# Expert tiles read twice, and turned on VectorE in 32x32 blocks instead of on TensorE

## The chip, the core and the metric

The kernel runs on one core of a Trainium2 chip. The metric is the device time in microseconds. The core has five engines that work side by side and wait for each other by semaphores: TensorE (PE, matrix products), VectorE (DVE), ScalarE (ACT), GpSimd (POOL) and SyncE (SP, which here only issues DMAs).

## The reference, cut to what matters

A graph layer with a rotation, a mixing layer and a mixture of experts over N = 6250 rows of D = 256 numbers. Only the last part is touched:

```python
xn = (x - mu) * rsqrt(var + EPS) * gamma + beta
logits = xn @ Wr + br
top_vals, top_idx = top_k(logits, 2)              # each row goes to 2 of 8 experts
w = softmax(top_vals)
for e in range(8):
    h = gelu(xn @ W1[e] + b1[e])                  # 256 -> 512
    y += (h @ W2[e] + b2[e]) * w_full[..., e]     # 512 -> 256
```

## The kernel before

The kernel first does the graph and mixing parts, all rows together (up to about 380 us). Of each row it then writes the normed values, its token number, mean, deviation and two gates (262 numbers, 1048 bytes) into `send_d`, a table in DRAM in which the rows are sorted by expert: POOL scatters them with indirect DMAs (`send_row`, L896), the rows for their first expert before the expert stage, those for the second expert during its first pairs of tiles.

The expert stage works through 106 tiles of 128 rows, each of one expert, in pairs (buffers b = 0 and 1). The engines' order for tile numbers is written out by hand:

- SP (`load_tile`, L617 to L619; `reload_tiles`, L621 to L626): waits until the tile that had the buffer has been turned (`xmT_psum`) and its row numbers used (`u_done`), reads the place of tile i+2 from a table into a register and issues one DMA of 128 x 262 numbers. In the first eight pairs it also writes a region of padding rows (`pad_region`, L605 to L607).
- PE (`moe_step`): turns tile i+2 into columns by two transposes into PSUM (`turn_x`, L2583 to L2589), then the first product of tile i+1 (L2597, 16 instructions), then the second product of tile i (L2607, 8 instructions).
- ACT: `moe_in` (L1245 to L1250) moves the turned tile from PSUM to `xmT` with the scale gamma and the shift beta, one number per partition and half; then the gelus of tile i+1 (L1261).
- DVE: copies the expert's W1 to `w1c` (`expert_columns`, L2112), takes the token numbers (L2094) and rebuilds the row (L2106, L2107, which tells `u_done`), and adds up results: L2117 in the first half of the tiles (about 395 to 625 us), L2124 to L2137 in the second.
- POOL: `send_back` (L909) scatters the results; in the second half `fetch_first` (L918) gathers each row's first result.

W1 and W2 of all experts are loaded into SBUF long before (L583, L584), one expert after another, W1 with its 256 input features laid on the partitions as two halves of 128.

## Time and profile before

| | us |
|---|---|
| median of 3 runs | 832.96 (830.98 to 834.35) |
| the profiled execution, its own time | 831.75 |
| span of the profiled execution | 829.9 |
| busy: PE / DVE / ACT / POOL | 664.6 / 507.8 / 435.9 / 405.1 |
| mean granted TensorE clock | 0.904 of full speed |

The profile is one execution. A busy PE is one that has instructions in it; the row of 40 slices shows PE at nine tenths or more in nearly the whole last half, where the expert stage lies. The chain that ended last is 59% PE.

### The profile page before, as it was taken

Reading aid. Unit: us, or ns where it says so; the run is one execution under the profiler, and the core shown is the slowest. Engines: PE = TensorE matmul, PEld = TensorE weight load, DVE = VectorE, ACT = ScalarE, POOL = GpSimd, SP = SyncE. Lnnn points to the kernel's source line nnn. Section 1 sums busy time; section 2 is a strip of 40 time slices with the busy share of each in tenths; the row PEclk is TensorE's granted clock in tenths of the full one; section 3 lists DMA queues with packets and bytes.
Section 4 is the critical chain, followed back from the end, with each engine's and each line's share of the span. In section 5 each row is a group of like instructions: output and inputs, shape, how many; then the busy total and the mean of one; then the engine's idle time right before and its main releaser. Section 6 shows DMA issues by size and latency. Waiting matters only on the chain.

```text
span 829.9 us, 18085 instructions
## 1 busy us (share of the span) xinstructions
PE 664.6 (80%) x4055; PEld 559.7 (67%) x4056; DVE 507.8 (61%) x1933; ACT 435.9 (53%) x1218; POOL 405.1 (49%) x493
## 2 busy tenths in 40 slices
PE   6577997275448896722989898989997999999996
PEld 4355674253247664512978787879997999999995
DVE  5998484268967686762344334434444777777774
ACT  6367662237504176652554445456664666666653
POOL 7674247415503135661356555653234666656554
PEclk8789899595569999965999999999998999999999
DMA  7820015203640044533233333322222333323331
GB/s 208 209 77 8 12 13 134 22 15 126 199 130 1 2 153 152 169 142 112 85 116 123 97 103 95 110 89 70 68 67 72 97 103 104 104 95 103 101 97 60
DMA packets 60749, 79.72 MB, mean 96 GB/s; under 512 B 15719, under 2 KB 49381, under 8 KB 60319
## 3 DMA queue, kind: packets, MB, share of 16 engines
q1 hardware_dynamic: 45145, 43.27, 17.8%
q0 software_dynamic: 14976, 35.38, 13.2%
q10 hardware_dynamic: 576, 0.54, 0.2%
q14 instruction: 40, 0.33, 0.1%
q8 instruction: 12, 0.20, 0.1%
HBM read 47.53 MB, written 33.13 MB: 97 GB/s over the span
## 4 chain that ended last, share of the span: by engine, by line
PE 59%; DVE 18%; issue 9%; another core or an unknown queue 4%; ACT 3%; DMA 2%; SPq 1%; ACTq 1%; POOL 1%; DVEq 1%; POOLq 0%
PE banks L2597 21%; PE banks L2607 21%; PE banks L2225 4%; PE banks L2204 3%; PE banks L2588 3%; PE banks L2549 2%; DVE R L1993 1%; DVE R L1737 1%; DVE topi L2019 1%; DVE R L1299 1%; DVE R L1752 1%; ACT R L978 1%; PE banks L2413 1%; DMA R<-in_x_dram 1%
## 5 line engine op out<-in xcount | busy, mean ns | idle before, releaser
L2607 PE MATMUL banks<-R 128*128 x848 | 203.5, 383 | 15.6 <-ACT R L1261 15.6
L2597 PE MATMUL banks<-R 128*128 128x128 f32 x1696 | 213.2, 279 | 2.5 <-issue 1.2
L1261 ACT ACTIVATE R<-banks,b1c 128x128 f32<-128x128 f32 x424 | 142.1, 368 | 124.4 <-PE banks L2597 83.4
L2597 PEld LDWEIGHTS banks<-R 128*128 128x128 f32 x1696 | 202.6, 195 | 3.9 <-ACT R L1248 1.9
L2607 PEld LDWEIGHTS banks<-R 128*128 128x128 f32 x848 | 154.4, 192 | 36.1 <-issue 19.2
L896 POOL DMA_INDIRECT send_d<-R,slot_all x98 | 95.8, 978 | 58.8 <-issue 37.7
L909 POOL DMA_INDIRECT first_d<-R,dest_now x54 | 63.2, 1170 | 120.1 <-DVE R L2117 108.7
L2112 DVE COPY R<-R 128x1024 f32 x106 | 74.3, 701 | 76.3 <-issue 48.4
L1248 ACT ACTIVATE R<-banks,bet_c,gam_c 128x128 f32<-128x128 f32 x212 | 85.6, 457 | 65.4 <-PE banks L2588 58.6
L909 POOL DMA_INDIRECT out_dram<-R,dest_now x52 | 64.0, 1230 | 33.6 <-issue 26.4
L918 POOL DMA_INDIRECT R<-first_d,get_now x52 | 53.9, 1036 | 50.9 <-DVE get_now L2094 28.2
L2225 PE MATMUL banks<-R 128*128 128x256 f32 (+1 forms) x196 | 55.0, 443 | 23.8 <-ACT R L1016 10.8
L2117 DVE TENSOR_TENSOR R<-banks,R 128x256 f32<-128x256 f32 x54 | 22.9, 425 | 78.3 <-PE banks L2607 41.2
L2225 PEld LDWEIGHTS banks<-R 128*128 128x128 f32 (+1 forms) x196 | 43.3, 226 | 32.9 <-ACT R L1016 13.6
L2549 PE MATMUL banks<-comb,R 128*128 128x274 f32 (+1 forms) x196 | 53.5, 402 | 0.0
L2588 PE MATMUL banks<-ident,R 128*128 128x128 f32 x212 | 41.8, 280 | 12.6 <-DMA R<-send_d 10.0
L2204 PE MATMUL banks<-R 128*128 128x512 f32 (+1 forms) x104 | 47.5, 602 | 0.6 <-ACT R L1006 0.6
L2588 PEld LDWEIGHTS banks<-ident,R 128*128 128x128 f32 x212 | 29.8, 144 | 24.9 <-DMA R<-send_d 7.7
L1260 ACT ACTIVATE R<-R 128x256 f32 x106 | 43.9, 414 | 2.7 <-DVE R L2137 2.7
L2106 DVE TENSOR_SCALAR R<-R 128x256 f32<-128x256 f32 x106 | 43.0, 406 | 0.0
L2549 PEld LDWEIGHTS banks<-comb,R 128*128 128x128 f32 (+1 forms) x196 | 34.6, 195 | 9.3 <-issue 0.6
L1218 ACT ACTIVATE R<-R 128x256 f32<-128x256 f32 (+1 forms) x49 | 24.3, 497 | 31.2 <-DVEq L1996 24.3
(543 smaller groups left out, 1002.5 us busy)
## 6 DMA issues: line engine op xcount, KB each, us to landing
R<-send_d SPq DMA_DIRECT2D x106, 131.0 KB
R<-in_L_ffn_W_dram SPq DMA_DIRECT2D x16, 512.0 KB
R<-in_x_dram SPq DMA_DIRECT2D x14, 512.0 KB, 4.5
R<-in_x_dram SPq DMA_DIRECT2D x5, 1024.0 KB, 10.8
send_d<-zrow SPq DMA_DIRECT2D x14, 131.0 KB, 5.1
send_d<-R,slot_all POOLq DMA_INDIRECT x98
erec_d<-R SPq DMA_DIRECT2D x1, 1400.0 KB
rec_d<-R SPq DMA_DIRECT2D x1, 1400.0 KB
```

The lines of the kernel that those rows point to most:

```text
L896: nc.gpsimd.indirect_dma_start(out=send_d, out_offset=bass.IndirectOffsetOnAxis(ap=slot_all[0:r, t, c:c + 1], axis=0), in_=row_all[0:r, t, ...
L909: nc.gpsimd.indirect_dma_start(out=into, out_offset=bass.IndirectOffsetOnAxis(ap=dest_now[b][:, :], axis=0), in_=yb[b], in_offset=None, bo ...
L918: nc.gpsimd.indirect_dma_start(out=firsts[b], out_offset=None, in_=first_d, in_offset=bass.IndirectOffsetOnAxis(ap=get_now[b][:, :], axis= ...
L1248: last = nc.scalar.activation(xmT[b][:, kb * P:(kb + 1) * P], bank[b][:, kb * P:(kb + 1) * P], ACT.Identity, bias=bet_c[:, kb:kb + 1], sca ...
L1261: last = nc.scalar.activation(hT[b][:, c, :], bank[2 + 2 * b + c // 2][:, (c % 2) * P:(c % 2 + 1) * P], ACT.Gelu, bias=b1c[:, bass.ds(e, 1 ...
L2112: nc.vector.tensor_copy(w1c[b].rearrange("p k h -> p (k h)"), w1s[:, bass.ds(e, 1), :, :].rearrange("p a k h -> p (a k h)"))\
L2204: last = mm(bank[2 + db][:, 0:W], wk[:, kb, db * P:(db + 1) * P], xnT[:, kb, bass.ds(tile_at(q) * P, W)], start=(kb == 0), stop=(kb == KB ...
L2225: last = mm(bank[6][:, kb * D:(kb + 1) * D], exT[0:r, t, kb * P:(kb + 1) * P], xng[b][0:r, t, :], start=(t == 0), stop=(t == nt - 1))
L2549: last = mm(into, xnT[:, kb, at:at + r], comb[:, kb, :], start=False, stop=(kb == KB - 1))
L2588: last = tr(bank[b][:, kb * P:(kb + 1) * P], xm[b][:, kb * P:(kb + 1) * P], ident[:, :])
L2597: last = mm(bank[2 + 2 * b + c // 2][:, (c % 2) * P:(c % 2 + 1) * P], w1c[b][:, kb, c * P:(c + 1) * P], xmT[b][:, kb * P:(kb + 1) * P], st ...
L2607: last = mm(bank[6 + b][:, 0:D], hT[b][:, c, :], w2s[:, bass.ds(e, 1), c, :].rearrange("p a h -> p (a h)"), start=(c == 0), stop=(c == H / ...
```

## The change

A tile is now loaded twice. Besides the 128 x 262 load into `xm`, four DMAs bring its 256 features into a new buffer `quads`: DMA g brings features 64g to 64g+63 of all 128 rows to the 32 partitions 32g to 32g+31, partition 32g+j holding rows j, 32+j, 64+j and 96+j, 64 numbers each (pieces of 256 bytes in DRAM). One VectorE instruction (`turn_rows`) then turns the eight 32x32 blocks of each partition group into `xmT`. TensorE's `turn_x` is gone. ACT scales in place, from SBUF to SBUF. As the features now lie on the partitions in another order (feature 64g+32k+i on partition 32g+i, half k), W1 is loaded in four DMAs per expert in that order, and gamma and beta are loaded again in it (eight small DMAs at the start).

```diff
@@ -260,6 +260,7 @@
+        quads = [moe(4, D // 4) for _ in range(2)]
@@ -307,6 +308,8 @@
+        gam_q = sb("gam_q", [P, KB])
+        bet_q = sb("bet_q", [P, KB])
@@ -545,6 +548,9 @@
 
             with nc.allow_non_contiguous_dma(reason="one column of a small vector"):
                 sp.dma_start(b1c[:, :, :].rearrange("p e c -> p (e c)"), b1.rearrange("e (c p) -> p (e c)", p=P)).then_inc(S["b1_loaded"], 16)
+                for dstt, s in ((gam_q, gamma), (bet_q, beta)):
+                    for g in range(4):
+                        sp.dma_start(dstt[32 * g:32 * g + 32, :], s[64 * g:64 * g + 64].rearrange("(k i) -> i k", k=KB)).then_inc(S["b1_loaded"], 16)
 
             sp.wait_ge(S["tables"], 1)
             sp.dma_start(rec_d[NE:NE + 2 * P, :].rearrange("(p l) r -> p (l r)", l=2), padrec[:, :]).then_inc(S["rec_out"], 16)
@@ -579,8 +585,9 @@
             sp.wait_ge(S["edge_dve"], SCALED)
             for e in range(NX):
                 if e:
-                    sp.wait_ge(S["w_loaded"], 32 * e)
-                sp.dma_start(w1s[:, e], W1[e].rearrange("(k p) h -> p k h", p=P)).then_inc(S["w_loaded"], 16)
+                    sp.wait_ge(S["w_loaded"], 16 * 5 * e)
+                for g in range(4):
+                    sp.dma_start(w1s[32 * g:32 * g + 32, e], W1[e, 64 * g:64 * g + 64, :].rearrange("(k i) h -> i k h", k=KB)).then_inc(S["w_loaded"], 16)
                 sp.dma_start(w2s[:, e], W2[e].rearrange("(k p) d -> p k d", p=P)).then_inc(S["w_loaded"], 16)
 
             sp.wait_ge(S["const"], 7)
@@ -616,12 +623,14 @@
 
             def load_tile(i, b):
                 r = sp.value_load(ttab[0:1, 1, bass.ds(i, 1)], min_val=0, max_val=2 * HALF - P)
+                for g in range(4):
+                    sp.dma_start(quads[b][32 * g:32 * g + 32, :, :], send_d[bass.ds(r, P), 64 * g:64 * g + 64].rearrange("(c j) f -> j c f", c=4)).then_inc(S[f"quads{b}"], 16)
                 sp.dma_start(xm[b], send_d[bass.ds(r, P), :]).then_inc(S[f"xm{b}"], 16)
 
             def reload_tiles(done):
                 for b in range(2):
 
-                    sp.wait_ge(S["xmT_psum"], done * 2 + (b + 1))
+                    sp.wait_ge(S["turned"], done * 2 + (b + 1))
                     sp.wait_ge(S["u_done"], done * 2 + (b + 1))
                     load_tile(done * 2 + (b + 2), b)
             for b in range(2):
@@ -1243,10 +1252,10 @@
 
 
             def moe_in(i, b):
-                act.wait_ge(S["xmT_psum"], i + 1)
+                act.wait_ge(S["turned"], i + 1)
                 for kb in range(KB):
-                    last = nc.scalar.activation(xmT[b][:, kb * P:(kb + 1) * P], bank[b][:, kb * P:(kb + 1) * P], ACT.Identity,
-                                                bias=bet_c[:, kb:kb + 1], scale=gam_c[:, kb:kb + 1])
+                    last = nc.scalar.activation(xmT[b][:, kb * P:(kb + 1) * P], xmT[b][:, kb * P:(kb + 1) * P], ACT.Identity,
+                                                bias=bet_q[:, kb:kb + 1], scale=gam_q[:, kb:kb + 1])
                 last.then_inc(S["xmT_done"], 1)
 
             def moe_gelu(i, b):
@@ -1269,7 +1278,7 @@
-            act.wait_ge(S["b1_loaded"], 16)
+            act.wait_ge(S["b1_loaded"], 16 * 9)
@@ -2083,7 +2092,7 @@
-            dve.wait_ge(S["w_loaded"], 16 * 2 * NX)
+            dve.wait_ge(S["w_loaded"], 16 * 5 * NX)
@@ -2105,6 +2114,11 @@
                 dve.wait_ge(S[f"xm{b}"], uses * 16 + 16)
                 TS(rebuilt[b], xm[b][:, 0:D], xm[b][:, DEV:DEV + 1], xm[b][:, MEAN:MEAN + 1], ALU.mult, ALU.add)
                 nc.vector.tensor_copy(gates[b][:, :], xm[b][:, GATE:GATE + 2]).then_inc(S["u_done"], 1)
+
+            def turn_rows(i, b, uses):
+                dve.wait_ge(S[f"quads{b}"], (uses + 1) * (16 * 4))
+                at_least(dve, S["h_psum"], (i - 1) * 2)
+                nc.vector.transpose(xmT[b].rearrange("p (k c j) -> p c k j", k=KB, c=4), quads[b].rearrange("p c (k i) -> p c k i", k=KB)).then_inc(S["turned"], 1)
 
             def expert_columns(i, b):
                 e = expert_of(i)
@@ -2138,6 +2152,7 @@
 
             def ahead(i, b, k):
                 const = isinstance(i, int)
+                turn_rows(i + 2, b, (i + 2) // 2 if const else k + 1)
                 destinations(i + 2, b, (i + 2) // 2 if const else k + 1)
                 expert_columns(i + 2, b)
@@ -2164,6 +2179,7 @@
+                    turn_rows(k * 2 + (b + 2), b, k + 1)
@@ -2576,17 +2592,10 @@
                 last = tr(bank[4][0:1, c * P:(c + 1) * P], entry[:, c:c + 1], ident[:, :])
             last.then_inc(S["entry_psum"], 1)
             pe.wait_ge(S["tiles_ready"], 1)
-            pe.wait_ge(S["w_loaded"], 16 * 2 * NX)
+            pe.wait_ge(S["w_loaded"], 16 * 5 * NX)
 
             def expert_of(i):
                 return pe.value_load(ttab[0:1, 0, bass.ds(i, 1)], min_val=0, max_val=NX - 1)
-
-            def turn_x(i, b, uses):
-                pe.wait_ge(S[f"xm{b}"], uses * 16 + 16)
-                at_least(pe, S["xmT_done"], i - 1)
-                for kb in range(KB):
-                    last = tr(bank[b][:, kb * P:(kb + 1) * P], xm[b][:, kb * P:(kb + 1) * P], ident[:, :])
-                last.then_inc(S["xmT_psum"], 1)
 
             def first_product(i, b):
                 pe.wait_ge(S["xmT_done"], i + 1)
@@ -2611,8 +2620,6 @@
-                if left > 2:
-                    turn_x(i + 2, b, (i + 2) // 2 if const else k + 1)
```

The order of the instructions on SP, in the first loop over pairs, for one tile of the first buffer. `R` is the region in which the tile buffers lie, `ttab` the table of tiles, ISA a register instruction. Before:

```order
L618 ISA [waits s_u_done,s_xmT_psum]
L618 TENSOR_LOAD ttab
L618 ISA x2
L619 ISA
L619 DMA R<-send_d 128x262
L624 REGISTER_ALU
```

and now:

```order
L625 ISA [waits s_u_done,s_turned]
L625 TENSOR_LOAD ttab
L625 ISA x2
L627 ISA
L627 DMA R<-send_d 32x4x64
L627 ISA
L627 DMA R<-send_d 32x4x64
L627 ISA
L627 DMA R<-send_d 32x4x64
L627 ISA
L627 DMA R<-send_d 32x4x64
L628 DMA R<-send_d 128x262
```

The one DMA became five, and the old one is the last of them; four register instructions stand between them.

The order on DVE, in the loop over the second half of the tiles, for the second buffer. `R<-R 128x1024` is the copy of W1, `s_first1` tells of the gathered first results. Before:

```order
L2089 ISA
L2089 TENSOR_LOAD ttab
L2089 ISA x2
L413 REGISTER_ALU
L2112 ISA [waits s_h_psum]
L2112 COPY R<-R 128x1024
L2124 SCALAR_TENSOR_TENSOR R<-R,gates 128x256 [waits s_first1,s_y_done,s_u_done]
```

and now:

```order
L416 REGISTER_ALU [waits s_quads1]
L2121 STREAM_TRANSPOSE R<-R 128x4x2x32 [waits s_h_psum]
L2098 ISA
L2098 TENSOR_LOAD ttab
L2098 ISA x2
L2126 ISA [waits s_h_psum]
L2126 COPY R<-R 128x1024
L2138 SCALAR_TENSOR_TENSOR R<-R,gates 128x256 [waits s_first1,s_y_done,s_u_done]
```

The transpose stands ahead of the reading of the expert's number and the copy, and with it a wait for the four loads.

## Rows read from the trace of the kernel before

**Rows 1.** Page, part 3: q1 holds SP's DMAs.

```profile
q1 hardware_dynamic: 45145, 43.27, 17.8%
```

**Rows 2.** Busy time by window of the expert stage, us (x instructions), clock, DMA share.

```profile
400.00:555.00 155.00, 136.39 (x898) 123.13 (x898) 60.99 (x206) 77.17 (x245) 90.00 (x84) 0.99 0.33 105
555.00:625.00 70.00, 70.00 (x491) 65.29 (x490) 32.64 (x111) 44.72 (x134) 20.76 (x19) 1.00 0.23 69
640.00:815.00 175.00, 174.20 (x1211) 162.01 (x1210) 125.04 (x410) 106.89 (x324) 105.02 (x93) 1.00 0.32 101
```

**Rows 3.** Chain of waits from 640 us: start, us, what.

```profile
645.20 0.22 PE banks L2588 x2
645.42 1.79 PE banks L2597 x16
647.20 1.73 PE banks L2607 x8
648.93 0.22 PE banks L2588 x2
```

**Rows 4.** Timeline from 436 us: start, us, engine, line, what [idle before].

```profile
438.44 1.49 POOL L909 DMA_INDIRECT first_d<-R,dest_now  x1 [0.30 <-issue]
...
440.24 0.97 POOL L896 DMA_INDIRECT send_d<-R,slot_all  x1 [0.30 <-issue]
...
441.27 0.63 ACT L1261 ACTIVATE R<-banks,b1c 128x128 f32<-128x128 f32 x2 [3.82 <-remote]
```

**Rows 5.** Chain of waits from 376 us: SP's padding writes.

```profile
378.33 0.72 SPq L606
...
381.22 0.49 SPq L606
...
381.74 0.15 SPq L606
...
382.15 0.33 SPq L607
...
382.53 0.27 SPq L606
...
383.24 2.27 DMA send_d<-zrow
```

**Rows 6.** Timeline from 372 us: the last scatter, the first tile.

```profile
377.78 0.96 POOL L896 DMA_INDIRECT send_d<-R,slot_all  x1 [0.30 <-issue]
...
386.35 6.67 SPq L619 DMA_DIRECT2D R<-send_d  x4
...
388.57 0.69 PE L2588 MATMUL banks<-ident,R 128*128 128x128 f32 x2 [6.28 <-DMA R<-send_d]
```

**Rows 7.** Line 624 in window 555:625: ns min/median/max of one.

```profile
L624 SPq ALU_OP  x9: 37/37/37, 560.3 to 619.4; - x9
```

**Rows 8.** The same line in window 640:815.

```profile
L624 SPq ALU_OP  x23: 3/586/601, 640.2 to 806.8; - x23
```

**Rows 9.** Timeline of DVE from 719.9 us.

```profile
719.99 0.48 DVE L2137 SCALAR_TENSOR_TENSOR R<-banks,wsecond,R 128x256 f32<-128x256 f32 x1 [0.42 <-PE banks L2607]
721.24 0.69 DVE L2112 COPY R<-R 128x1024 f32 x1 [0.77 <-issue]
...
723.21 0.16 DVE L2107 COPY gates<-R 128x2 f32<-128x2 f32 x1
...
723.80 0.48 DVE L2137 SCALAR_TENSOR_TENSOR R<-banks,wsecond,R 128x256 f32<-128x256 f32 x1
724.72 0.72 DVE L2112 COPY R<-R 128x1024 f32 x1 [0.44 <-PE banks L2597]
```

**Rows 10.** Waits of SP in window 0:400: us in total, times, longest.

```profile
SPq L555 <- POOLq L753: 17.8, 1, 17.8
...
SPq L593 <- DVEq L1812: 7.7, 1, 7.7
```

**Rows 11.** Page, part 5: the transposes.

```profile
L2588 PE MATMUL banks<-ident,R 128*128 128x128 f32 x212 | 41.8, 280 | 12.6 <-DMA R<-send_d 10.0
```

More of the change, by code:

```diff
@@ L388, in gnn_layer @@
                   "w_loaded bias_loaded ends_ready pads0 pads1 zeros_out entry_ready entry_psum tiles_ready top_sent next_sent gates_ok xt0 xt1 xm0 xm1 dest_ready back_own "
-                  "xmT_psum xmT_done w1_own b1_loaded h_psum hT_done y_psum y_done ysc0 ysc1 "
+                  "quads0 quads1 turned xmT_done w1_own b1_loaded h_psum hT_done y_psum y_done ysc0 ysc1 "
                   "first0 first1 mixed u_done t_done wexp_need wexp_done "
```

## The prediction

> **What bounds the kernel now.** I read the page first, then the windows, then the chain of waits, and last the rows of SP. In the expert stage each tile takes 26 instructions of PE (2 transposes, 16 and 8 products), so the windows give the time of a tile [rows 2]: from 400 to 555 us 898 / 26 = 34.5 tiles at 4.49 us, from 555 to 625 us 18.9 tiles at 3.71 us, from 640 to 815 us 46.6 tiles at 3.76 us. The reader is to see that PE is busy without a gap in the second and third window, and lacks 18.6 us of 155 in the first. The chain names only PE there: 0.22 us for the transposes, 1.79 and 1.73 us for the products, 3.73 us for a tile [rows 3]. That the transposes are busy for 41.8 us in all [rows 11] is no measure of what they cost, since PE overlaps them with what follows; the chain's 0.22 us is. In the first window POOL scatters rows beside the results, and ACT sits idle for 3.82 us before a gelu, until POOL's burst is over (it ends at 441.21) [rows 4]; so there the period is set by POOL's burst and not by PE alone.
>
> **What it removes.** 0.22 us of PE per tile. Where PE is the bound, a tile could take 3.52 us: 18.9 + 46.6 = 65.5 tiles x 0.22 = -14.4 us. In the first window 34.5 x 0.22 = -7.6 us if the whole pair moves with PE, and 0 if POOL's burst holds the period; I take 0, as the burst is what ends the wait in rows 4.
>
> **What it adds on DVE.** One transpose of 128x256. No row has one; the nearest, another DVE instruction over 128x256, takes 0.48 us, the copy of four times as much 0.69 us [rows 9]. I take 0.48, with 0.3 and 0.9 as the ends. In the second half of the tiles DVE now waits 0.77 and 0.44 us ahead of the copy of W1, for its own register steps [rows 9], and the transpose stands ahead of these steps, which can run beside it; then it costs some 0.1 us. From L2137 to L2137 is 3.81 us without a wait at its end, and 3.66 us in the next tile with one of about 0.41 at its end. So DVE needs 3.53 us per tile and would need 3.6: less than now, more than the 3.52 of PE. If nothing hides it, 4.0 us: (4.0 - 3.76) x 46.6 = +11 us, which is part of the high end. Behind the waiting transpose stand the copy of W1 and the results of the tile before, and for these PE waits.
>
> **What it adds on SP.** A load of one DMA takes 1.09 us when SP is undisturbed (382.15 to 383.24), of which 0.38 is the DMA (382.15 to 382.53) [rows 5]. The other 0.71 is the table read, checks and address steps; about 0.14 I take for the address, which is computed anew ahead of each of the four new DMAs. So a load becomes 0.57 + 4 x 0.52 + 0.38 = 3.03 us, with its wait and a share of the loop's branch 3.2 us per tile. That alone is less than the 3.7 us of a tile.
>
> But SP doesn't run undisturbed. Beside POOL's indirect DMAs the steps from 378.33 to 381.22 took 2.89 us, and the same steps from 381.74 to 382.53 took 0.79 us: 3.7 times as long, and this lasted 2.5 us beyond the end of POOL's last scatter (377.78 + 0.96) [rows 5, 6]. In the quiet window one register step of SP is 37 ns [rows 7], in the late one, where POOL is busy for 105 of 175 us [rows 2], the same step is 586 ns [rows 8]. Now this is harmless, since SP has one DMA per tile and waits for DVE the rest of the time. With 21 steps per load instead of 9 it isn't.
>
> Late window: at the least the 0.3 to 0.55 us of disturbance grow with the steps, to 0.7 us or more: 3.9 us. At the most SP does in POOL's 2.25 us per tile (105 / 46.6) only 2.25 / 3.7 = 0.6 us of its work and loses 1.65 us: 4.85 us. I take 1.2 us, 4.4 us per tile: (4.4 - 3.76) x 46.6 = +30 us. Ends: 3.52 us, -11 us; and 4.85 us, +51 us.
>
> First window, per pair: two loads and, in the first eight pairs, a padding write: 2 x 3.2 + 1.1 + 0.2 = 7.7 us, later 6.6 us, against a pair of 8.98 us in which POOL is busy for 90 / 155 x 8.98 = 5.2 us. At 3.7 times the time SP loses 3.8 us of these: 11.5 and 10.4 us, some 7 x 2.5 + 9 x 1.4 = +30 us. At the other end it fits, and the -7.6 us remain. I take +15, as SP waits for DVE for a part of the burst and loses nothing then.
>
> Middle window: POOL has one scatter per tile and the step is quiet [rows 7]. Here the loop through the buffer counts. From `u_done` to the issue of the fourth piece 0.05 + 0.57 + 3 x 0.52 + 0.14 = 2.3 us, from an issue to the use of the data 2.2 us (386.35 to 388.57) [rows 6], from the start of the transpose to `u_done` about 2.9 us (as from the end of L2137 at 720.47 to 723.37) [rows 9]: 7.4 us for two tiles, 3.7 us for one, as now. I take 0, with -4 and +4 as the ends. At the stage's start nothing covers the loads: the first tile's pieces are issued 1.6 us later, the second's load starts 2.1 us later: +3 us.
>
> **The other parts.** The eight small DMAs at the start cost SP under 6 us, ahead of a wait for POOL of 17.8 us; the 24 more DMAs for W1 at 0.37 us are 8.9 us, ahead of a wait for DVE of 7.7 us [rows 10], so at most 1.2 us show, on loads of x that aren't the next bound. 0. ACT reads SBUF instead of PSUM, 0.1 us either way per tile beside an ACT busy for 107 of 175 us [rows 2]. 0.
>
> **The transfers.** q1 took 17.8% of 16 engines' 829.9 us for 45145 packets, 52 ns each [rows 1]. 512 more packets are 1.7 us per engine and tile; now the engines are busy for 0.32 x 3.76 = 1.2 us [rows 2]. 2.9 us is below 4.4. The Trainium skill (DMA: Bandwidth & Descriptors, Specifications) says that under 512 bytes a transfer turns into read-modify-write; the new pieces have 256 bytes, and no row here shows the price of one. If it doubles the packet's time, the sum is that of the third rival below.
>
> **Sum.** Own time of the execution 831.75 + 3 + 15 + 0 + 30 = 880 us; the median of the runs is 1.2 us above that execution: 881 us.
>
> **Rivals.** (1) *SP stays quiet enough.* The disturbance hits one step per load however many there are, as rows 8 (median 586 ns on one step) would also fit; against it speak rows 5, where every step is slow. Then the loop of 3.7 us holds in the middle and late windows (-3 us), the first stays, +3 at the start: 833 us, between 826 and 842. (2) *The loads are hidden and PE's saving shows.* For this the landing of the small pieces and the steps to `u_done` must be 0.4 us shorter in 7.4 than I count: -14.4 + 3, and 0 to -7.6 in the first window: 822 to 814 us, say 819. For it speaks that PE is the only name in the chain now [rows 3]; against it that the loop has no slack left. It decides which of the two is longer, 3.52 us or the loop. (3) *The transfer engines become the bound.* At 104 ns per small packet 3.35 us are added to the 1.2, 0.85 and 1.5 us that the engines are busy per tile in the late, middle and first window: 4.55, 4.2 and 4.85 us: +37, +9, +12, +3: 894 us. It is the same sign, but with SP waiting rather than late.
>
> **How the numbers follow.** Forecast 0.57, rival 1 0.20, rival 2 0.15, rival 3 0.08. What a measurement can tell from no change is 0.5%, 829 to 837 us. Faster: rival 2 and a fifth of rival 1, 0.19. Same: half of rival 1, 0.10. Slower: the rest, 0.71. The forecast's own range is 850 to 905 us. The range, 824 to 905 us, leaves out most of rival 2 and the top of rival 3 and of the bounds, together about 0.2. If the slower feeding of PE also lowers its granted clock (0.99 and 1.00 now [rows 2]), the time is above the range.
>
> **What would show it.** Right: in the late window a tile takes 4.2 to 4.6 us, PE is idle before L2597 or DVE before its transpose for a DMA that landed late, and SP's issues of one load stretch over more than 3.5 us, while in the middle window a tile stays at 3.6 to 3.8 us. Wrong: a tile at 3.52 us with PE without gaps (rival 2); SP waiting for `u_done` as now and the DMA share above 0.8 (rival 3); DVE without idle time (then the transpose is what I under-priced); a gain in the first window, where I see none.

## The result, and the profile after

| | before | after |
|---|---|---|
| median, us | 831.36 (828.57 to 834.35, 10 runs) | 878.21 (871.83 to 883.58, 10 runs) |
| ratio | | 1.0559 [1.0523, 1.0595] |
| span of the profiled execution, us | 829.9 | 876.4 |
| busy: PE / DVE / ACT / POOL, us | 664.6 / 507.8 / 435.9 / 405.1 | 663.0 / 551.2 / 435.1 / 394.9 |
| mean granted TensorE clock | 0.904 | 0.895 |

The changed kernel is 5.6% slower, 46.9 us by the medians and 46.5 us by the two spans. The forecast was 881 us.

Where the 46.5 us lie is read from the starts of the second products, one per tile (L2607 before, L2616 after; tile 0 is the first):

| stage | before, us | after, us | difference | forecast |
|---|---|---|---|---|
| up to tile 0 | 396.4 | 402.2 | +5.8 | +3 |
| tiles 0 to 33, POOL also scatters rows | 146.6 | 164.4 | +17.8 | +15 |
| tiles 33 to 53, the quiet middle | 77.6 | 78.2 | +0.6 | 0 |
| tiles 53 to 104, the second half | 199.2 | 222.6 | +23.4 | +30 |
| behind the last | 10.1 | 9.0 | -1.1 | 0 |

The windows of the profile after, cut at those stages (the columns are those of [rows 2]):

```profile
402.00:566.00 164.00, 129.42 (x791) 114.00 (x790) 70.97 (x231) 75.88 (x231) 79.50 (x77) 0.95 0.44 120
600.00:628.00 28.00, 28.00 (x194) 26.35 (x193) 18.09 (x56) 17.66 (x56) 7.77 (x9) 1.00 0.44 109
666.00:866.00 200.00, 175.74 (x1115) 151.36 (x1114) 147.02 (x467) 105.79 (x327) 101.19 (x94) 0.99 0.45 119
```

A tile now has 24 instructions of PE. In the middle window PE has no gap and a tile takes 3.5 us, 0.22 less than before: there the change does what it removes. In the late one PE lacks 24 us of 200, and 1115 / 24 = 46.5 tiles take 4.30 us each, against 3.76. The transfer engines are busy for 0.45 of the time, and the granted clock stays at 0.99, so neither explains the gap. In the first window the granted clock is 0.95, against 0.99 before: TensorE's clock was at its lower level (1.2 GHz) for 17 of the 164 us, and for 3.4 of 155 before. What that adds to the stage wasn't parted from the rest; PE is busy there for 129 of 164 us.

Parts 3, 4 and 5 of the page after: SP's queue, the chain that ended last by engine, and the new instruction.

```profile
q1 hardware_dynamic: 107225, 57.20, 25.5%
...
SPq 24%; issue 23%; DVE 20%; PE 18%; another core or an unknown queue 4%; DMA 4%; DVEq 3%; ACT 3%; POOL 1%; ACTq 0%; POOLq 0%
...
L2121 DVE STREAM_TRANSPOSE R<-R 128x256 f32<-128x256 f32 x106 | 47.1, 444 | 83.4 <-DMA R<-send_d 68.1
```

Before, the chain was 59% PE and 1% SP. Now SP's issuing (SPq) is its largest part with 24%, and DVE sits idle for 68.1 us ahead of its transposes because a load has not landed (17.5 us of these lie between 666 and 866 us).

What SP waits for in the second half, engine and line, releaser, us in total, times, longest: the kernel before (640 to 815 us), then the one after (666 to 866 us).

```profile
SPq L625 <- DVE gates L2107: 57.6, 24, 4.2
```

```profile
SPq L634 <- DVE gates L2116: 1.0, 3, 0.6
```

SP had time to spare and now has none. The view finds the releaser of only some of the waits (24 for 45 loads before); by the gaps in SP's own records ahead of the waiting instruction SP stood still for 88.9 of the 175 us before, half of the time, and for 3.1 of the 200 us after. The reader is to see that the engine which sets the pace has changed: not because SP waits for something new, but because it hardly waits at all. In the first window it is the same: by the gaps, SP stood still for 45.3 of the 143 us up to 543 us before and for 2.6 of 164 us after, where a load takes 3.95 us. One piece of the chain of waits of after, from 703.5 us (start, us, what), shows the steps of one load, the place where [rows 3] had PE alone:

```profile
703.57 0.14 SPq L625
703.74 0.16 SPq L625
703.90 0.05 issue
703.95 0.36 SPq L625
704.36 0.72 SPq L627
705.12 0.70 SPq L627
705.89 0.29 SPq L627
706.36 0.34 SPq L627
706.79 0.38 SPq L628
```

And the steps of L627 by kind (duration in ns, minimum, median, maximum), in the quiet middle window of after:

```profile
L627 SPq MOVE R<-send_d x32: 29/29/587, 600.0 to 627.5; - x32
L627 SPq DMA_DIRECT2D R<-send_d x32: 15/317/542, 600.1 to 627.6; - x32
L627 SPq FUSED_REGOPS  x32: 37/37/37, 600.4 to 628.0; - x32
```

and in the late one:

```profile
L627 SPq FUSED_REGOPS  x183: 3/26/725, 665.3 to 860.2; - x183
L627 SPq MOVE R<-send_d x183: 3/23/722, 666.0 to 860.2; - x183
L627 SPq DMA_DIRECT2D R<-send_d x183: 3/276/732, 666.8 to 860.3; - x183
```

These answer to [rows 7, 8]. FUSED_REGOPS, a register step of 37 ns without exception in the one, takes up to 725 ns in the other. The medians hardly differ: it is single steps that are held for about 0.72 us, not all of them that are slower. In the 45 loads of the late window 49 steps, each load having 17 of them, took over 0.6 us; between 600 and 628 us none did. Over whole loads (from the reading of the tile's place to the end of the last issue, mean over the stretch) the trace gives 3.13 us in the middle (566 to 628 us) and 3.76 us in the late window; before, 1.26 and 1.14 us.

### The profile page after: what moved, and what is told of

It reads as the page before. It is cut to its first block, busy times and chain, and to the rows that moved or that the text cites. A ratio compares the mean times of both kernels' runs of the same rounds, so it can differ in the third digit from the quotient of the medians.

```text
span 876.4 us, 18912 instructions
## 1 busy us (share of the span) xinstructions
PE 663.0 (76%) x3843; PEld 543.1 (62%) x3844; DVE 551.2 (63%) x2039; ACT 435.1 (50%) x1218; POOL 394.9 (45%) x493
## 4 chain that ended last, share of the span: by engine, by line
SPq 24%; issue 23%; DVE 20%; PE 18%; another core or an unknown queue 4%; DMA 4%; DVEq 3%; ACT 3%; POOL 1%; ACTq 0%; POOLq 0%
SPq L627 14%; SPq L625 5%; PE banks L2241 4%; PE banks L2220 3%; SPq L628 3%; DMA R<-send_d 2%; PE banks L2606 2%; PE banks L2565 2%; PE banks L2616 2%; DVEq L2098 2%; DVE R L1746 1%; DVE R L2002 1%; DVE R L2138 1%; DMA R<-in_x_dram 1%
## 5 line engine op out<-in xcount | busy, mean ns | idle before, releaser
L2606 PE MATMUL banks<-R 128*128 128x128 f32 x1696 | 222.1, 286 | 74.6 <-issue 32.9
L2606 PEld LDWEIGHTS banks<-R 128*128 128x128 f32 x1696 | 208.2, 198 | 104.8 <-issue 78.0
L2616 PE MATMUL banks<-R 128*128 x848 | 204.6, 385 | 5.6 <-ACT R L1270 5.6
L1257 ACT ACTIVATE R<-R,bet_q,gam_q 128x128 f32<-128x128 f32 x212 | 93.0, 486 | 217.4 <-DVE R L2121 119.1
L2616 PEld LDWEIGHTS banks<-R 128*128 128x128 f32 x848 | 156.2, 194 | 24.0 <-issue 6.5
L1270 ACT ACTIVATE R<-banks,b1c 128x128 f32<-128x128 f32 x424 | 134.1, 368 | 19.3 <-PE banks L2606 11.5
L905 POOL DMA_INDIRECT send_d<-R,slot_all x98 | 100.0, 1021 | 59.0 <-issue 40.0
L918 POOL DMA_INDIRECT first_d<-R,dest_now x54 | 54.3, 1005 | 143.7 <-DVE R L2131 128.6
L2121 DVE STREAM_TRANSPOSE R<-R 128x256 f32<-128x256 f32 x106 | 47.1, 444 | 83.4 <-DMA R<-send_d 68.1
L918 POOL DMA_INDIRECT out_dram<-R,dest_now x52 | 58.8, 1130 | 27.4 <-issue 19.5
L987 ACT ACTIVATE R<-R,nmr,rstd 128x256 f32<-128x256 f32 (+1 forms) x49 | 25.5, 593 | 32.8 <-remote 22.0
L2565 PEld LDWEIGHTS banks<-comb,R 128*128 128x128 f32 (+1 forms) x196 | 35.5, 200 | 10.1 <-issue 0.8
L807 POOL DMA_INDIRECT R<-erec_d,R x33 | 33.7, 1021 | 11.5 <-issue 9.4
```

The lines of the kernel that those rows point to most:

```text
L905: nc.gpsimd.indirect_dma_start(out=send_d, out_offset=bass.IndirectOffsetOnAxis(ap=slot_all[0:r, t, c:c + 1], axis=0), in_=row_all[0:r, t, ...
L918: nc.gpsimd.indirect_dma_start(out=into, out_offset=bass.IndirectOffsetOnAxis(ap=dest_now[b][:, :], axis=0), in_=yb[b], in_offset=None, bo ...
L1257: last = nc.scalar.activation(xmT[b][:, kb * P:(kb + 1) * P], xmT[b][:, kb * P:(kb + 1) * P], ACT.Identity, bias=bet_q[:, kb:kb + 1], scal ...
L1270: last = nc.scalar.activation(hT[b][:, c, :], bank[2 + 2 * b + c // 2][:, (c % 2) * P:(c % 2 + 1) * P], ACT.Gelu, bias=b1c[:, bass.ds(e, 1 ...
L2565: last = mm(into, xnT[:, kb, at:at + r], comb[:, kb, :], start=False, stop=(kb == KB - 1))
L2606: last = mm(bank[2 + 2 * b + c // 2][:, (c % 2) * P:(c % 2 + 1) * P], w1c[b][:, kb, c * P:(c + 1) * P], xmT[b][:, kb * P:(kb + 1) * P], st ...
```

## The experiments

Three groups of four kernels, each group on one chip with runs of the kernel before beside it. "Late tile" is the mean time of a tile between the 65th and the 95th second product of the profiled execution; 3.73 us in the kernel before, 4.25 us after. "SP's load" is the mean from the reading of the place to the last issue in the second half. It counts how long SP works on a load, not whether it then has to wait. "SP waits" is the share of the late window that lies in the gaps ahead of its waiting instruction; it is 0.51 in the kernel before.

| | change | ratio to before | late tile, us | SP's load, us | SP waits |
|---|---|---|---|---|---|
| e1 | before, four unused pieces on SP | 1.0772 [1.0691, 1.0853] | 4.28 | 3.22 | 0.20 |
| e2 | after, two pieces on SP, two on ACT | 1.0151 [1.0077, 1.0224] | 3.62 | 3.03 | 0.08 |
| e10 | after, three on SP, one on ACT | 1.0332 [1.0264, 1.0401] | 3.95 | 3.53 | 0.02 |
| after | four on SP | 1.0559 [1.0523, 1.0595] | 4.25 | 3.76 | 0.02 |
| e11 | after, all four on ACT | 1.0809 [1.0749, 1.0869] | 4.29 | 1.15 | 0.62 |
| e3 | after, one DMA, 512 x 256 bytes | 0.9901 [0.9858, 0.9945] | 3.62 | 1.97 | 0.36 |
| e8 | after, one DMA, 128 x 1024 bytes | 0.9883 [0.9791, 0.9976] | 3.62 | 1.93 | 0.37 |
| e4 | after, no gathers by POOL | 1.0250 [1.0182, 1.0317] | 3.70 | 3.11 | 0.07 |
| e5 | before, an unused transpose on DVE | 1.0003 [0.9975, 1.0031] | 3.73 | 1.16 | 0.52 |
| e6 | before, no turning on PE | 0.9854 [0.9775, 0.9933] | 3.54 | 1.35 | 0.40 |
| e7 | after, one DMA, rows turned rightly | 1.0562 [1.0499, 1.0624] | 4.36 | 3.07 | 0.21 |
| e9 | e3 with e7's transpose | 0.9881 [0.9825, 0.9936] | 3.62 | 2.01 | 0.31 |
| e12 | after, W1 in one DMA per expert | 1.0555 [1.0479, 1.0631] | 4.23 | 3.80 | 0.02 |

In e3, e4, e6, e8, e9 and e12 other numbers reach the products than in the reference, so these six price a part of the work and are no candidates for use.

### Whose price is it: the pieces, the turning, or both (e1 to e4)

The theory was the forecast's: SP's steps, held up beside POOL's indirect DMAs. Against it stood the packets and bytes, the work of DVE, and SP's own DMAs.

**e1.** The kernel before, with the four pieces ahead of the 128 x 262 load, which TensorE's turning still uses, and a wait of DVE for the pieces ahead of L2106, so that the loads of one buffer don't meet. In `load_tile`:

```
+ for g in range(4):
+     sp.dma_start(quads[b][32*g:32*g+32, :, :], ...)      # as in the change; nobody reads quads
  sp.dma_start(xm[b], send_d[bass.ds(r, P), :])
```

> The kernel before, tiles still turned on TensorE, plus the four piece loads per tile on SP into a buffer that nobody reads (DVE only waits for them ahead of L2106, so that loads of one buffer don't meet). Theory 1 (SP's issue work is the price): SP has the same 21 steps per load as in the changed kernel, so a tile of the late window takes some 4.2 us instead of 3.73, and the first window is as long as in the changed kernel: 870 to 880 us, though 0.22 us of PE are back. Theory 2 (the price lies in the new chain load, DVE transpose, ACT, PE, or in DVE's work): the pieces are off the path here and the time stays at 831 to 838 us.

Measured: 1.0772 (889.74 us against 822.82), a late tile of 4.28 us. That is more than the changed kernel loses and more than was expected, and the trace (of an execution of 895.7 us, the longest of the four) shows that it is lost in another way. SP's load takes 3.22 us, hardly more than in the quiet window, and SP waits for DVE (660 to 820 us):

```profile
SPq L628 <- DVE gates L2111: 33.3, 27, 6.6
```

The chain of waits of e1 shows the path (start, us, what):

```profile
706.37 0.09 DVE gates L2111
...
707.33 0.32 SPq L621
...
708.95 0.71 SPq L621
...
709.77 2.27 DMA R<-send_d
...
712.17 0.43 PE banks L2592 x2
```

The load that PE's transposes need is now the last of five, so from `u_done` (L2111) to the transposes it takes 5.7 us. The loop through the buffer sets this tile, not an SP without a pause, and tiles 33 to 53, where POOL is quiet, took 90.3 us against 77.6 before and 78.2 in the changed kernel. That the late tile comes out within 0.03 us of the changed kernel's is a coincidence. e1 shows that four more issues ahead of the load can cost this much without any new work on DVE or ACT; it doesn't show that they cost it in the same way. That is left to e2 to e4.

**e2.** The changed kernel; SP issues pieces 0 and 1, ACT pieces 2 and 3, behind its scaling of the tile that had the buffer:

```
+ def pieces(i, b):                      # ACT, right behind moe_in of tile i - 2
+     r = act.value_load(ttab[0:1, 1, bass.ds(i, 1)], ...)
+     for g in range(2, 4):
+         act.dma_start(quads[b][32*g:32*g+32, :, :], ...)
```

> The changed kernel with two of the four piece loads of a tile issued by ACT, behind the scaling of the tile that had the buffer; SP keeps two and the 128x262 load. Theory 1 (SP's issue work): a load on SP falls to some 2.2 us undisturbed and 3.2 us disturbed, less than 3.52 us, so PE binds the late window at 3.52 to 3.6 us per tile: 815 to 835 us. Theory 2 (the bytes and packets of the small pieces): the same packets fly, the time stays at 870 to 880 us. Rival within theory 1: ACT, which now has 2.3 us of work per tile, gets 1.6 us of issue steps more, and 3.9 us per tile would be its own bound: 845 to 850 us.

Measured: 832.33 us against 822.82, ratio 1.0151, a late tile of 3.62 us. With the same DMAs, packets and bytes the late loss is gone, so it isn't in the transfers. What is left is not in the late tiles: tiles 0 to 33 took 151.8 us in its trace, against 146.6 before, and tiles 33 to 53 took 80.6 against 77.6 (the two traces are from different chips). ACT also got SP's waits for the end of the scatters in this run, whose price wasn't measured.

**e3.** The changed kernel with one DMA for the four:

```
- for g in range(4):
-     sp.dma_start(quads[b][32*g:32*g+32, :, :], ...)
+ sp.dma_start(quads[b], send_d[bass.ds(r, P), 0:260].rearrange("p (c f) -> p c f", c=4)[:, :, 0:64])
```

> The changed kernel with the four piece loads replaced by one DMA of 512 pieces of 256 bytes to all 128 partitions (the numbers land in another order, so the expert stage computes something else). Theory 1 (number of DMAs that SP issues): a load takes 1.6 us of SP; the late window is bound by PE at 3.52 us per tile: 832 - 46 x 0.22 - 19 x 0.22 + 2 = 820 us, 812 to 825. Theory 2 (packets of 256 bytes): their number and size are the same as in the changed kernel, so the time stays at 870 to 880 us.

Measured: 816.94 us against 822.82, ratio 0.9901. It is 1% faster than the kernel before, with all 256 byte pieces of the change still there. Its second half and what SP waits for in it:

```profile
640.00:805.00 165.00, 163.97 (x1089) 146.61 (x1088) 141.65 (x455) 102.65 (x318) 103.98 (x91) 1.00 0.47 138
```

```profile
SPq L633 <- DVE gates L2115: 55.2, 40, 2.6
```

PE is busy again for 164 of 165 us, and SP again waits for DVE for a third of the time (0.36 by the gaps). POOL is as busy as before and the DMA share even higher than in after (0.47 and 0.45). DVE's transpose and ACT's scaling in place are done as in the changed kernel here, at a tile shorter than before: so the late loss comes neither from them nor from the packets, but from the number of issues on SP.

**e4.** The changed kernel, and POOL's `fetch_first` in the second half reduced to its semaphore:

```
- nc.gpsimd.indirect_dma_start(out=firsts[b], ..., in_=first_d, ...)
+ pool.sem_inc(S[f"first{b}"], 16)
```

> The changed kernel without POOL's gathers of the first results in the second half of the tiles (their buffers hold zeros; the scatters stay). Theory 1 with POOL's indirect DMAs as the cause of SP's slow steps: POOL is busy half as long in the late window, SP's load falls from 4.25 us to 3.6 or 3.7 us, the first window stays: 878 - 46 x 0.6 = 850 us, 845 to 858. Rival (SP is slowed by its own DMAs, whatever POOL does): a tile of the late window stays at 4.2 us, 872 to 878 us.

Measured: ratio 1.025, a late tile of 3.70 us with SP's five DMAs all there. The steps of L627 from 660 to 820 us:

```profile
L627 SPq FUSED_REGOPS  x172: 17/37/42, 660.6 to 818.0; - x172
L627 SPq MOVE R<-send_d x172: 6/29/430, 660.7 to 818.1; - x172
L627 SPq DMA_DIRECT2D R<-send_d x172: 14/317/508, 660.7 to 818.2; - x172
```

With one indirect DMA of POOL per tile instead of two, no FUSED_REGOPS exceeds 42 ns, and no step of any kind reaches the 0.72 us that are frequent in after. SP's load falls from 3.76 to 3.11 us, its value in the quiet window (3.13). The tile falls by 0.55 us. So POOL's second DMA per tile is what slows SP; the first one next to nothing. It need not be a gather: in the first window of after all of POOL's 77 DMAs are scatters, 2.3 per tile, and there a load takes 3.95 us. Why an indirect DMA of POOL holds SP's sequencer, by its issuing or by its traffic, isn't shown by any run; e4 took both away.

### DVE's part and PE's part alone (e5, e6)

**e5.** The kernel before, with `nc.vector.transpose(aside[b]..., spare...)` per tile at the place of `turn_rows`, on buffers that nothing else uses.

> The kernel before, with one unused 128 x 4 x 2 x 32 transpose on DVE per tile, of a buffer of zeros, at the place where the changed kernel has turn_rows; nothing waits for it and it waits for nothing. It prices DVE's own part alone. The changed kernel's transposes took 444 ns each. Theory (DVE has room: 107 of 175 us busy in the late window): between no change and +0.1 us in each of the 46.6 late tiles, ratio 0.998 to 1.006. Rival (DVE's order is a part of the late loop, and its 0.44 us show by half): +0.24 us x 46.6 = +11 us, ratio 1.013.

Measured: 1.0003 [0.9975, 1.0031], late tile 3.73 us as before. The transpose itself costs nothing; it took 440 ns.

**e6.** The kernel before, with `turn_x` removed from PE, and in `reload_tiles` and `moe_in`:

```
- sp.wait_ge(S["xmT_psum"], done * 2 + (b + 1))      # in reload_tiles
+ sp.wait_ge(S["xmT_done"], done * 2 + (b + 1))
...
- act.wait_ge(S["xmT_psum"], i + 1)
+ act.wait_ge(S[f"xm{b}"], uses * 16 + 16)
+ at_least(act, S["h_psum"], (i - 1) * 2)
- ... bank[b][:, kb * P:(kb + 1) * P], ACT.Identity,
+ ... xm[b][:, kb * P:(kb + 1) * P], ACT.Identity,
```

> The kernel before without the two transposes on PE per tile: ACT scales the tile as it was loaded, straight from the load's buffer, so the rows enter the products unturned; SP issues one DMA per load as before. It is the upper end of what the change could give. Theory: 0.22 us x 65.5 tiles = -14.4 us in the middle and late windows, nothing in the first, where POOL's bursts hold the period: ratio 0.982 (0.979 to 0.986), a late tile at 3.52 us. Rival: the first window follows too, -22 us, ratio 0.973. Other rival: the loop from the row numbers through SP to the load holds 3.7 us, ratio above 0.995.

Measured: 0.9854 [0.9775, 0.9933], 12 us of 823 (6 to 19 by the interval), late tile 3.54 us. The trace's tiles 0 to 33 took 140.7 us, in e5's (on the same chip, same stage as before) 144.6: a part of the saving may lie in the first window too, which one trace each can't settle. I take this as the most that the change could give; by the two ratios e3 gets two thirds of it, within wide intervals.

### One DMA that turns rightly (e7 to e9)

e3 pointed to a version that beats both kernels, if the one DMA could bring the numbers in the order that the turning needs. With row 4j + c of the tile on partition 32g + j, chunk c, three steps in the source are enough:

**e7.**

```
- for g in range(4):
-     sp.dma_start(quads[b][32*g:32*g+32, :, :], ...)
+ sp.dma_start(quads[b].rearrange("p c f -> p (c f)"),
+              send_d[bass.ds(r, P), 0:D].rearrange("r (g f) -> g r f", g=4))
- nc.vector.transpose(xmT[b].rearrange("p (k c j) -> p c k j", ...), ...)
+ nc.vector.transpose(xmT[b].rearrange("p (k j c) -> p c k j", ...), ...)
```

> The changed kernel with its four piece loads as one DMA of 512 pieces of 256 bytes (row 4j + c of the tile goes to partition 32g + j, chunk c, and the transpose writes its columns 4 numbers apart), so all is computed as in the reference. Theory (the price of the change is the number of SP's steps, which POOL's DMAs make slow): as the run with one DMA and its numbers in another order, ratio to before 0.990 (0.985 to 0.996), a late tile at 3.6 us. Rival: a transpose that writes 16 bytes apart, or a DMA with four passes over the rows, costs more than the plain one: a late tile at 3.8 us or more, ratio above 1.0.

Measured: 869.29 us against 823.04, ratio 1.0562; a late tile of 4.36 us. With two DMAs per load instead of five it is as slow as the changed kernel. SP waits for DVE again (36.0 us from 660 to 850 us), so the number of its steps doesn't set the pace this time. Three things stand out in its trace. The transpose took 637 ns:

```profile
L2120 DVE STREAM_TRANSPOSE R<-R 128x256 f32<-128x256 f32 x106 | 67.5, 637 | 98.7 <-DMA R<-send_d 76.5
```

The issue of the second DMA, the 128 x 262 load, took SP 1.38 us on average, against 0.26 in e3, so that a load of two DMAs takes SP as long as one of five in a quiet window (3.07 us). In e7:

```profile
L627 SPq DMA_DIRECT2D R<-send_d x44: 1068/1410/1759, 660.2 to 847.3; - x44
```

And the transfer is another one. The view of the DMAs, each window in 40 slices, busy tenths of 16 engines and GB/s. First e3, 587 to 591 us, in which the load is issued at 587.6:

```profile
DMA  7420000000000000433999999987400031000000
GB/s 287 164 82 0 0 0 0 0 0 0 0 0 0 0 0 0 28 44 77 200 212 253 313 269 258 296 283 262 147 11 0 0 114 3 1 0 0 0 0 0
```

then e7, 593 to 598 us, a load issued at 589.75 and the next at 593.8:

```profile
DMA  3323332210000000001387821123797875333332
GB/s 97 88 57 72 78 85 79 69 59 34 25 0 0 0 0 0 0 23 27 106 279 238 287 41 37 33 59 72 153 230 218 284 246 175 83 74 74 74 81 87
```

In e3 the 512 pieces go out at nine tenths of the engines and some 270 GB/s and are over 1.4 us after the first. In e7 there are long stretches of three tenths at some 75 GB/s, a quarter of it, at both ends of the window: the tail of the one load and the start of the other. The median time of one 256 byte packet is 18 ns in both. Counted over the second half, some 13 packets of the pieces were in flight on average in e3 and 5 in e7, and the last piece landed 2.1 and 4.1 us after the start of its issue, the 128 x 262 load 2.6 and 4.5 us after it. SP's queue also has packets of 4 bytes: 32 per load in e3, 16 for each DMA, as in the kernel before, and 20 per load in e7, which fits 16 engines for the one DMA and 4 for the other.

**e9.** e3's DMA with e7's transpose, to part the two.

> The kernel with one DMA of 512 pieces in the order of the rows (e3; its numbers reach the transpose in another order), but with the transpose of e7, which writes its columns 4 numbers apart. It parts the two differences between e3 (ratio 0.990, late tile 3.62 us) and e7 (1.056, 4.37 us). In e7 a transpose took 637 ns instead of 443, and the load's 512 packets went out with about 5 in flight instead of about 13, landing 4.5 us after the issue instead of 2.4. Theory (the four-fold outermost dimension of the load spreads it over few transfer engines, and the load is late): DVE's 0.19 us are hidden: late tile 3.6 to 3.7 us, ratio 0.990 to 1.000. Rival (DVE's longer transpose is what made e7 slow): late tile above 4 us, ratio above 1.03.

Measured: 0.9881 [0.9825, 0.9936], late tile 3.62 us, and the transpose again at 638 ns. The longer transpose is hidden, and what made e7 slow is its load: the pieces that come late over a few engines, and the long issue behind them (0.18 us on average in e9). The two weren't measured apart. The outermost step of e7's source has 4 counts, that of e3's has 128. The Trainium skill (DMA: Bandwidth & Descriptors, Why a DMA increments its semaphore by 16 and not by 1) says that a transfer goes to the largest number of engines up to 16 that divides the outermost dimension of both sides: 4 here. The trace agrees, with 75 GB/s against 270, 5 packets in flight against 13 and 20 packets of 4 bytes per load against 32. The theory of e7's expectation had missed this; its rival had named a DMA with four passes over the rows as one of two possible prices.

**e8.** The changed kernel with `sp.dma_start(quads[b]..., send_d[bass.ds(r, P), 0:D])` for the four.

> The changed kernel with its four piece loads replaced by one DMA of 128 pieces of 1024 bytes (whole rows; other numbers reach the transpose). Same issues, same bytes, a quarter of the packets of the kernel with one DMA of 512 pieces. Theory (packets are not on the path): the same as that kernel within 0.5%, ratio to before 0.985 to 0.995. Rival (pieces of 256 bytes land later or take engines from others): at least 0.1 us per tile faster than with 512 pieces, ratio to before 0.977 or lower.

Measured: 0.9883 [0.9791, 0.9976], late tile 3.62 us as e3. A quarter of the packets, same bytes: no difference. q1's time says the same: 26.0% of 16 x 816.3 us with 102137 packets in e3, 24.7% of 16 x 815.9 us with 61433 in e8.

### How much a piece costs, and where ACT ends (e10, e11), and W1 (e12)

**e10 and e11** are e2 with `range(3, 4)` and `range(0, 4)` on ACT, the rest on SP.

> The changed kernel with one of the four pieces issued by ACT, three by SP (e2 had two and two: late tile 3.62 us, ratio 1.015; the changed kernel itself has four on SP: 4.27 us). Theory (SP's steps back to back set the late tile, some 0.7 us for one issue): SP needs 4.27 - 0.7 = 3.6 us per tile, which is just hidden: late tile 3.6 to 3.8 us, ratio 1.01 to 1.02. Rival (ACT's part in e2 did more than take steps from SP): half way between, late tile 3.95 us, ratio 1.035.

> The changed kernel with all four pieces issued by ACT in the loops, so that SP issues only the 128 x 262 load per tile as in the kernel before. In e2 ACT needed 0.40 us per piece and 0.6 us for the place, without the slow steps of SP. Theory (what counts is that SP isn't the one to do them, but ACT's order has gelus behind them, which PE waits for): 0.8 us more ahead of each gelu than in e2, of which e2's slack takes a part: late tile 3.7 to 4.3 us, ratio 1.02 to 1.06. Rival (ACT has room for them all): as e2, late tile 3.62 us, ratio 1.005 to 1.015.

Measured: e10 1.0332, late tile 3.95 us. That is the rival's number, not the theory's. But it is no effect of ACT: one issue taken from SP is worth 0.30 us (4.25 to 3.95), the next 0.33 (to 3.62, the floor that e3 has too). I had priced an issue at 0.7 us, as if each were held up; it is the average that counts, some of the steps beside POOL and most not. SP's load itself fell by 0.23 us here and by 0.50 with the next. SP's wait from 687 to 842 us in e10:

```profile
SPq L635 <- DVE gates L2139: 1.4, 5, 0.4
```

SP is still the bound at four DMAs. e11: 1.0809, above both expectations, with the late tile of 4.29 us at the top of the theory's; tiles 0 to 33 (172.1 us) and 33 to 53 (91.1) are longer too. SP there waits for DVE for 97.0 us of 160, so it isn't the bound. What remains is ACT's order, in which the reading of the place and four issues stand ahead of the next gelu, for which PE waits; that is argued from the order and not measured by a run of its own. Nor is ACT free of held steps, as the expectation had it: in e2 24 of the 713 steps that ACT's sequencer did between 402 and 540 us took 0.6 to 0.8 us. Of one, two and four pieces on ACT two was the best; three wasn't tried.

**e12.** The changed kernel with W1 loaded as before.

> The changed kernel with W1 loaded in one DMA per expert as before (its features then meet others of the turned rows). It prices the 24 further weight loads on SP. Theory (they are hidden behind SP's waits, and the later start of the expert stage comes from the first two tile loads of five DMAs): no change against the changed kernel, ratio to before 1.052 to 1.060. Rival (they delay the stage's start): the first second product comes at least 2 us earlier and the ratio is 1.052 or lower.

Measured: 1.0555 [1.0479, 1.0631], first second product at 403.9 us (402.2 in after). The further weight loads cost nothing that this run can show (its interval is 0.8% wide to either side), as forecast, and don't explain the later start.

## Why the prediction was right, step by step

**The bound changes from PE to SP.** Right, and shown for the late window: SP hardly waits there any more, two issues moved to ACT (e2) or one DMA in place of four (e3) remove the loss, and a loss of 0.30 us per issue lies between (e10). That POOL's second DMA per tile is what makes SP slow is shown by e4. e1 loses as much by another path and doesn't count here.

**SP's quiet load.** Forecast 3.03 us for the five DMAs, measured 3.13 in the middle window.

**Late window.** Forecast 4.4 us per tile, +30 us; measured 4.30 by the window and 4.25 between tiles 65 and 95, in all +23.4. The mechanism was right and the size too large by 6.6 us: the tile was composed as 3.03 us for the load, 0.17 around it and 1.2 of disturbance, and the runs give 3.13, 0.49 (4.25 - 3.76) and 0.63 (3.76 - 3.13). The term that was mis-sized is the disturbance, by a factor of two; the steps around the load, counted too low, gave half of it back. e4 shows the same from the other side: without the gather the tile is 0.55 us shorter, SP's load 0.65. The reading behind the 1.2, that steps beside POOL take 3.7 times as long [rows 5, 6], was taken where one step of 0.7 us followed another; of a load's 17 steps in the late window only 1.1 were as long. The bounds of 3.52 and 4.85 us held. A second part of the difference lies at the turn from the first half to the second: tiles 53 to 57 took 22.7 us before and 20.6 after.

**First window.** Forecast +15, measured +17.8. The path is the forecast one, with SP at 3.95 us per load and next to no waits; but the 15 was half of a sum of 30 for which I had only a guess, so that it came so near is in part luck. Its two parts weren't measured apart. I had cost PE's saving at nothing, and the runs leave it open: without TensorE's turning and with at most two DMAs per load tiles 0 to 33 took 140.7 us (e6), 142.1 (e3), 144.3 (e8) and 146.1 (e9), with it 146.6 (before) and 144.6 (e5).

**Middle window.** Forecast 0 with the loop of 7.4 us for two tiles as the bound at 3.7. The stage came out at +0.6, but not so: tiles 41 to 49 took 3.51 us each, with PE without a gap, so the loop was shorter than counted and PE's saving showed (-1.8 us over these eight); the eight before them lost 0.6 and the four behind 1.8. This step failed, and its size hid it: the 0 came out by luck. By the forecast's own sign, 3.6 to 3.8 us per tile in this window, it was wrong; rival 2 had named the shorter loop.

**Start.** Forecast +3, measured +5.8. What makes it stays open. The first second product came at 389.6 to 403.9 us in the runs with five DMAs at the first loads, at 391.7 to 397.8 in those with two, and at 393.1 to 396.4 with one. That spread, over three chips and more, is larger than the term.

**DVE's transpose.** Forecast 0.48 us, hidden; measured 0.44, and hidden (e5), even at 0.64 (e9).

**PE's saving.** Forecast 0.22 us per tile and -14.4 us; e6 gave 0.19 per late tile and -12 us (6 to 19).

**The other parts.** W1 cost nothing (e12). The eight small loads had no run of their own, but behind them SP still waits 15.4 us for POOL (17.8 before), so they are hidden. ACT's reading from SBUF wasn't measured apart; e3's late tile leaves no room for a cost there.

**The rivals.** (1) *SP stays quiet enough* falls with the late tile of 4.25 us, though its thought, that single steps are hit, is half true: the hits are single, but a load of 17 steps meets 1.1 of them and one of 6 steps met 0.02 (before). It isn't the number of steps alone: with two DMAs per load and POOL just as busy (e3) it was 0.14. (2) *The loads are hidden* holds in the middle of the stage only, and for e3. (3) *Transfer engines as the bound* falls: the share was 0.45, not above 0.8, and e3 and e8 don't differ. It had priced a 256 byte packet at 104 ns, twice the mean packet's; the trace has 18. The rule of the Trainium skill (DMA: Bandwidth & Descriptors, Specifications) that below 512 bytes a transfer turns into read-modify-write doesn't show as a price in these loads from DRAM: 18 ns for 256 bytes, 46 for 1024, by the medians of e3 and e8.

No version of the change that computes the whole reference beats the kernel before. The nearest is e2, 1.5% above it. e3, e8 and e9 bring the numbers in another order. Whether one DMA can bring them in an order that is right and spreads over all engines, or rows stored otherwise by POOL's scatter could, wasn't tried.

## What to carry to other kernels

Before moving work off the bound engine, count what the new path asks of the engine that only issues: steps per period, quiet and beside the other engines' traffic. Here four more issues turned the half of its time that SP had to spare into none, and the same bytes in one issue turned the loss of 5.6% into a gain of 1% (e3, which brings the numbers in an order that computes something else). A run that reaches the same time isn't yet the same cause: e1 matched the late tile to 0.03 us with SP waiting for a fifth of the time. When several DMAs are merged into one, look at the outermost count on both sides, since a merged DMA that spreads over 4 engines gave all of it back.

## What the runs showed of the hardware that was not expected

- Register and issue steps of SP are held for about 0.72 us, singly, while POOL issues two or more indirect DMAs per tile and SP runs on without a pause: 42 of 813 steps between 696 and 866 us of after. With two per tile and time to spare it was 4 of 448 (before, 645 to 815 us) and 6 of 541 (e3, 635 to 805 us). With one per tile of 3.7 us it was 0 of 962 (e4, 650 to 820 us). It costs about 0.6 us per load of five DMAs.
- In the first window the same happens to ACT where ACT issues DMAs (24 of 713 steps in e2, 402 to 540 us; 16 of 966 in e11, 402 to 570 us) and next to never where it issues none (1 of 446 in after, 402 to 566 us; 0 of 437 before); DVE had 1 of 322 in after's and PE's loads none. So it fits a hold on the sequencers that issue DMAs. In e2's late tiles ACT had none of 1070 all the same, and SP 64 of 678: what decides which of the two is met stays open.
- A quiet issue of a piece on ACT took 0.32 us, as on SP (e2).
- A DMA of 512 x 256 bytes took hardly more of the transfer engines' time than one of 128 x 1024 (26.0% and 24.7%, e3 and e8), and its last piece landed 2.1 us after the start of its issue; with an outermost count of 4 it landed after 4.1 us, and the next issue on SP took 1.38 us on average instead of 0.26 (e7, e3).
- The 128 x 256 float32 transpose in 32x32 blocks takes 443 ns, and 638 ns when its output columns lie 16 bytes apart (e9).
